# Query weights of a pair in six TensorE instructions, and tokens normalised two steps ahead

### Which function is being tuned?

```python
xn = layernorm(x)                                   # x: 8 x 512 x 256
# attention, 16 heads: 128 plain and 64 rotated query columns each
q = rmsnorm(xn @ q_a_w.T, q_a_ln_w) @ q_b_w.T       # 192 latent columns -> 16 x (128 + 64)
kv_a = xn @ kv_a_w.T                                # 64 latent + 64 rotated key columns
kv = rmsnorm(kv_a[..., :64], kv_a_ln_w) @ kv_b_w.T  # 16 x (128 keys + 128 values)
# rotate q_rope and k_rope, causal softmax, mix the values
s = out @ o_w.T
# 8 experts, each on 64 tokens of every batch entry, 256 -> 1024 -> 256
g = silu(gelu(xe @ w1 + b1) @ w2 + b2)
return x + s * g
```

### What was edited?

The `query` job makes four matmuls and two transposes where it made twelve instructions: the last 64 latent columns of a pair's weights are loaded twice, side by side, so that one product fills all 128 output rows; the rotated rows of two heads stand in the two halves of the partitions and are turned by one transpose of 128x128, into columns of the bank that are not adjacent. The weights of a pair come in eight transfers instead of four. The tokens have two buffers after the normalisation; statistics, roots and normalisation stand four, three and two steps ahead of the `norm` jobs (three, two and one before), and those jobs three steps later. At the start the jobs take five different banks, both statistics come ahead of both normalisations, and ScalarE loads the Gelu table first and splits two tiles of weights between its copies. Some loads change places in the queue. The split activations have three buffers instead of four.

```diff
     x_in = sb("x_in", [P, 2, UNIT, DIM])
-    xn = sb("xn", [P, UNIT, DIM])
-    stats = sb("stats", [P, UNIT, 6])
+    xn = sb("xn", [P, 2, UNIT, DIM])
+    stats = sb("stats", [P, 2, UNIT, 6])
     mean_var = sb("mean_var", [P, 2, UNIT, 2])
...
     kv_ln = sb("kv_ln", [P, KV_LORA])
-    wqn = sb("wqn", [P, 2, 2, Q_LORA])
-    wqr = sb("wqr", [ROPE, 2, 2, Q_LORA])
+
+    wqn = sb("wqn", [P, 2, 2, 2 * P])
+    wqr = sb("wqr", [P, 2, 2 * P])
     wkv = sb("wkv", [P, 2, 2, 2, KV_LORA])
...
     gelu = sb("gelu", [P, 2, CAP * BATCH])
-    act_h = sb("act_h", [P, 4, CAP * BATCH], FP32R)
-    act_l = sb("act_l", [P, 4, CAP * BATCH], FP32R)
+    act_h = sb("act_h", [P, 3, CAP * BATCH], FP32R)
+    act_l = sb("act_l", [P, 3, CAP * BATCH], FP32R)
     z = sb("z", [P, TILES, DIM])
...
     LAG = 2
-    GAINS, SMALL = 4, 5
+    GAINS, PAIR_LOADS = 4, 16 * 8
...
-        first = 2 * FT * (q // HALVES - 1) + 4 + 4 * (q % HALVES)
+        first = 2 * FT * (q // HALVES - 1) + 7 + 4 * (q % HALVES)
         timed += [(first + 2 * k, ("norm", (q, k))) for k in range(KD)]
...
     step_of = {job: s for s, job in timed}
-    home_of = [WORK[n % len(WORK)] for n in range(len(jobs))]
+    home_of = [(5, 6, 7, 4, 3)[n] if n < FIRST else WORK[n % len(WORK)] for n in range(len(jobs))]
+
+    behind = [max((m for m in range(n) if home_of[m] == home_of[n]), default=None) for n in range(len(jobs))]
     freed = [sum(job[0] not in BY_SCALAR for job in jobs[:n + 1]) for n in range(len(jobs))]
...
-    STATS_AT, ROOT_AT, NORM_AT = norm_steps(3), norm_steps(2), norm_steps(1)
+    STATS_AT, ROOT_AT, NORM_AT = norm_steps(4), norm_steps(3), norm_steps(2)
     GAIN_AT = {step_of["query", p] - 3: p for p in range(PAIRS)}
...
                 sp.dma_start(wo_in[:, odd], o_rows[:, :, p * 2 * VDIM:(p + 1) * 2 * VDIM]).then_inc(s_pair[odd], 16)
-                sp.dma_start(wqn[:, odd], q_b_rows[0:NOPE, heads]).then_inc(s_pair[odd], 16)
-                sp.dma_start(wqr[:, odd], q_b_rows[NOPE:QK, heads]).then_inc(s_pair[odd], 16)
+                for to, cols in ((slice(0, Q_LORA), slice(0, Q_LORA)), (slice(Q_LORA, 2 * P), slice(P, Q_LORA))):
+                    sp.dma_start(wqn[:, odd, :, to], q_b_rows[0:NOPE, heads, cols]).then_inc(s_pair[odd], 16)
+                    for hh in range(2):
+                        sp.dma_start(wqr[hh * ROPE:(hh + 1) * ROPE, odd, to], q_b_rows[NOPE:QK, 2 * p + hh, cols]) \
+                            .then_inc(s_pair[odd], 16)
                 sp.dma_start(wkv[:, odd], kv_b_rows[:, heads]).then_inc(s_pair[odd], 16)
...
             for e in range(EXPERTS):
+                if 3 <= e < PAIRS - 2:
+                    load_pair(e + 2)
                 if e + 2 < EXPERTS:
...
                     load_x(e + 4)
+                if e < 3:
+                    load_pair(e + 2)
+                if e in (0, 2):
                     load_x(e + 5)
-                if e + 2 < PAIRS:
-                    load_pair(e + 2)
                 if e in (1, 3, 5):
...
-            for n in range(FIRST):
+            act.wait_ge(s_const, 3)
+            act.activation(keep["warm"][:, :], keep["minus_half"][:, 0:1], ACT.Gelu)
+            for n in range(KD):
                 take(n)
-            act.activation(keep["warm"][:, :], keep["minus_half"][:, 0:1], ACT.Gelu)
-            for k in range(FT):
+            for k in range(2):
+                split_w1(0, k)
+            for n in range(KD, FIRST):
+                take(n)
+            for k in range(2, FT):
                 split_w1(0, k)
...
                 for b in range(UNIT):
-                    ins = dve.bn_stats(stats[:, b, :], x_in[:, q % 2, b, :])
+                    ins = dve.bn_stats(stats[:, q % 2, b, :], x_in[:, q % 2, b, :])
                 ins.then_inc(s_stats, 1)
                 dve.wait_ge(s_stats, q + 1)
                 for b in range(UNIT):
-                    ins = dve.bn_aggr(mean_var[:, q % 2, b, :], stats[:, b, :])
+                    ins = dve.bn_aggr(mean_var[:, q % 2, b, :], stats[:, q % 2, b, :])
                 ins.then_inc(s_var, 1)
 
             def normalise(q):
-                if q > 0:
-                    dve.wait_ge(s_work, number["norm", (q - 1, KD - 1)] + 1)
+                if q >= 2:
+                    dve.wait_ge(s_work, number["norm", (q - 2, KD - 1)] + 1)
                 dve.wait_ge(s_var, q + 1)
                 dve.wait_ge(s_rstd, q + 1)
                 for b in range(UNIT):
-                    ins = dve.tensor_scalar(xn[:, b, :], x_in[:, q % 2, b, :], mean_var[:, q % 2, b, 0:1],
+                    ins = dve.tensor_scalar(xn[:, q % 2, b, :], x_in[:, q % 2, b, :], mean_var[:, q % 2, b, 0:1],
                                             rstd[:, q % 2, b:b + 1], ALU.subtract, ALU.mult)
...
-            statistics(0)
-            normalise(0)
-            statistics(1)
-            normalise(1)
+            for q in range(HALVES):
+                statistics(q)
+            for q in range(HALVES):
+                normalise(q)
             for n in range(FIRST):
...
                 ps = bank[home_of[n]]
-                if n >= len(WORK):
-                    pe.wait_ge(*left(n - len(WORK)))
+                if behind[n] is not None:
+                    pe.wait_ge(*left(behind[n]))
                 if kind == "norm":
...
                     for b in range(UNIT):
-                        ins = pe.transpose(ps[:, b * P:(b + 1) * P], xn[:, b, k * P:(k + 1) * P], ident[:, :])
+                        ins = pe.transpose(ps[:, b * P:(b + 1) * P], xn[:, q % 2, b, k * P:(k + 1) * P], ident[:, :])
                 elif kind == "turn":
                     if at > 0:
                         pe.wait_ge(s_work, number["output", at - 1] + 1)
-                    pe.wait_ge(s_pair[at % 2], 64 * (at // 2 + 1))
+                    pe.wait_ge(s_pair[at % 2], PAIR_LOADS * (at // 2 + 1))
                     for hh in range(2):
...
                     odd = at % 2
-                    pe.wait_ge(s_pair[odd], 64 * (at // 2 + 1))
+                    pe.wait_ge(s_pair[odd], PAIR_LOADS * (at // 2 + 1))
                     pe.wait_ge(s_gain, at + 1)
-                    for i, rows, out_rows in ((0, slice(0, P), slice(0, P)), (1, slice(P, Q_LORA), slice(0, 64)),
-                                              (1, slice(P, Q_LORA), slice(64, P))):
+                    for i in range(2):
+                        cols = slice(i * P, (i + 1) * P)
                         for hh in range(2):
                             c = i * PW + hh * HW
-                            pe.matmul(ps[out_rows, c:c + KV_LORA], wqn[:, odd, hh, rows], wkv[:, odd, hh, 0, :],
-                                      start=True, stop=True)
-                            turned = ps[out_rows, c + KV_LORA:c + HW]
-                            if out_rows.start == 0:
-                                ins = pe.transpose(turned, wqr[:, odd, hh, rows], ident[0:ROPE, 0:ROPE])
-                            else:
-                                ins = pe.matmul(turned, wqr[:, odd, hh, rows], ident[0:ROPE, 0:ROPE], start=True,
-                                                stop=True)
+                            pe.matmul(ps[:, c:c + KV_LORA], wqn[:, odd, hh, cols], wkv[:, odd, hh, 0, :], start=True,
+                                      stop=True)
+                        turned = ps[:, i * PW:(i + 1) * PW].rearrange("p (h c) -> p h c", h=2)[:, :, KV_LORA:]
+                        ins = pe.transpose(turned, wqr[:, odd, cols], ident[:, :])
                 elif kind == "output":
...
-                                ins = pe.matmul(ps, a[:, (FT * e + j) % 4, cols], w[:, j, :],
+                                ins = pe.matmul(ps, a[:, (FT * e + j) % 3, cols], w[:, j, :],
                                                 start=(j == 0 and i == 0 and t % 2 == 0),
```

More of the change, by code:

```diff
@@ L347, in gain @@
                 pool.wait_ge(s_gains, 16 * GAINS)
-                pool.wait_ge(s_pair[p % 2], 64 * (p // 2 + 1))
+                pool.wait_ge(s_pair[p % 2], PAIR_LOADS * (p // 2 + 1))
                 w = wkv[:, p % 2].rearrange("p h v r -> p (h v) r")
@@ L508, in _ @@
                 dve.wait_ge(s_gelu, s + 1)
-                if s >= 4:
-                    dve.wait_ge(s_down, s - 3)
-                dve.tensor_copy(act_h[:, s % 4, :], gelu[:, s % 2, :]).then_inc(s_act_h, 1)
+                if s >= 3:
+                    dve.wait_ge(s_down, s - 2)
+                dve.tensor_copy(act_h[:, s % 3, :], gelu[:, s % 2, :]).then_inc(s_act_h, 1)
                 dve.wait_ge(s_act_h, s + 1)
-                dve.tensor_tensor(act_l[:, s % 4, :], gelu[:, s % 2, :], fp(act_h[:, s % 4, :]),
+                dve.tensor_tensor(act_l[:, s % 3, :], gelu[:, s % 2, :], fp(act_h[:, s % 3, :]),
                                   ALU.subtract).then_inc(s_act, 1)
```

### What did one profiled run look like?

One profiled execution on the slowest core, in us unless ns is written; L12 is line 12 of the kernel. 1 busy time (PEld: TensorE's weight loads), 2 busy tenths in 40 slices (PEclk: granted clock), 3 DMA queues, 4 the chain that ended last, 5 costly groups with the idle time before them and its releaser, 6 DMA issues.

```text
span 1059.1 us, 26448 instructions
## 1 busy us (share of the span) xinstructions
PE 995.4 (94%) x9287; PEld 888.4 (84%) x9287; DVE 888.9 (84%) x2298; ACT 776.6 (73%) x2072; POOL 594.2 (56%) x761
## 2 busy tenths in 40 slices
PE   3799998999799999999999999999999999999985
PEld 3688887788679899889889998998898899889875
DVE  4777766665579999999999999999999999999984
ACT  3244443442499888888899888988888888888882
POOL 3223323221288758866876886586678749765420
PEclk9899998999799999999999999999999999999997
DMA  9447362730246875788788679767766876767785
GB/s 302 152 151 214 121 187 96 210 105 21 69 76 113 170 140 107 144 163 134 124 141 178 109 124 182 133 122 134 159 127 131 172 133 113 144 122 140 138 152 109
DMA packets 401587, 147.35 MB, mean 139 GB/s; under 512 B 343728, under 2 KB 395312, under 8 KB 401456
## 3 DMA queue, kind: packets, MB, share of 16 engines
q1 hardware_dynamic: 400544, 145.27, 66.0%
q10 hardware_dynamic: 912, 0.39, 0.1%
HBM read 44.96 MB, written 16.78 MB: 58 GB/s over the span
## 4 chain that ended last, share of the span: by engine, by line
PE 62%; DVE 6%; ACT 3%; issue 2%; POOL 1%; DMA 0%; POOLq 0%; DVEq 0%; SPq 0%
PE bank L1054 33%; PE bank L1086 13%; PE bank L1140 9%; PE bank L1092 5%; DVE split L1040 3%; PE bank L1096 2%; DVE probs L1012 1%; ACT probs L953 1%; ACT split L962 1%; PE bank L1072 0%; ACT q_tok L936 0%; PE bank L1075 0%; PE bank L1074 0%; DMA sin<-in_sin_table 0%; POOL q_tok L789 0%
## 5 line engine op out<-in xcount | busy, mean ns | idle before, releaser
L953 ACT ACTIVATE probs<-probs,neg_max 128x128 f32<-128x128 f32 (+3 forms) x512 | 291.0, 568 | 42.5 <-DVE neg_max L1012 40.0
L1012 DVE CUSTOM_DVE_ANT_0 probs<-bank,mask 128x128 f32<-128x128 f32 (+3 forms) x512 | 248.6, 486 | 50.7 <-PE bank L1054 40.7
L1040 DVE SCALAR_TENSOR_TENSOR split<-probs,split 128x768 f16<-128x768 f32 (+1 forms) x256 | 274.8, 1074 | 0.0
L1054 PE MATMUL bank<-keyt_h,qt_h 128*128 128x256 f32 (+2 forms) x512 | 193.7, 378 | 15.9 <-DVE neg_max L1012 15.0
L783 POOL TENSOR_TENSOR q_turn<-q_tok,cos 128x256 f32<-128x256 f32 x124 | 119.9, 967 | 150.2 <-ACT q_tok L936 135.3
L962 ACT ACTIVATE split<-probs 128x768 f16<-128x768 f32 (+1 forms) x256 | 189.2, 739 | 0.0
L1054 PE MATMUL bank<-keyt_h,qt_l 128*128 128x256 f32 (+2 forms) x512 | 166.4, 325 | 0.0
L1054 PE MATMUL bank<-keyt_l,qt_h 128*128 128x256 f32 (+2 forms) x512 | 165.7, 324 | 0.0
L1140 PE MATMUL bank<-lat,turned 128*128 128x64 f16 x3840 | 135.5, 194 | 3.1 <-issue 3.1
L1140 PEld LDWEIGHTS bank<-lat,turned 128*128 128x128 f16 x3840 | 120.5, 98 | 10.1 <-issue 4.5
L356 POOL TENSOR_TENSOR w_l<-w_in,w_h 128x256 fp32r<-128x256 f32 x64 | 49.5, 781 | 140.8 <-ACT w_h L396 140.7
(11 more groups left out here) (131 smaller groups left out, 2472.5 us busy)
## 6 DMA issues: line engine op xcount, KB each, us to landing
w_in<-in_L_ffn_w SPq DMA_DIRECT2D x16, 1024.0 KB, 5.6
xs<-xt_scratch SPq DMA_DIRECT2D x16, 512.0 KB, 4.9
x_in<-in_L_attn_hidden_states SPq DMA_DIRECT2D x8, 512.0 KB, 5.5
xt_scratch<-xt_h SPq DMA_DIRECT2D x8, 512.0 KB, 7.2
xt_scratch<-xt_l SPq DMA_DIRECT2D x8, 512.0 KB, 6.3
z_scratch<-z SPq DMA_DIRECT2D x16, 256.0 KB, 3.4
turned<-split SPq DMA_TRANSPOSE x256, 3.4
gate<-z_scratch SPq DMA_DIRECT2D x8, 512.0 KB, 4.6
```

The lines of the kernel that those rows point to most:

```text
L953: act.activation(span, span, ACT.Exp, scale=-1.0, bias=neg_max[:, t:t + 1], accum_out=sums[:, h % 2, t:t + 1]).then_inc(s_probs, 1)
L1012: dve.tensor_tensor_reduce(out=probs[:, h % 2, home(t)], in0=score_bank[s % 2][:, 0:N], in1=mask[:, SEQ - N:SEQ], scale=-SCALE, scalar=-NE ...
L1040: dve.scalar_tensor_tensor(split[:, h % 2, 1, cols], probs[:, h % 2, cols], P_SCALE, split[:, h % 2, 0, cols], ALU.mult, ALU.subtract).the ...
L1054: ins = pe.matmul(ps, a, w, start=(first and i == 0), stop=(last and i == 2))
```

### How fast was the old version?

| what | value |
|---|---|
| median of 3 runs | 1064.37 us (1059.95 to 1064.91) |
| the profiled execution, its own time | 1060.9 us |
| its span | 1059.1 us |
| TensorE busy, matmul / weight load | 94% / 84% of the span |
| VectorE, ScalarE, GpSimd busy | 84%, 73%, 56% |
| mean granted clock of TensorE | 0.977 of full speed |

### Faster or slower?

The kernel now needs 3.3% less time.

The changed kernel takes 1026.67 us (median of 4 runs, 1025.53 to 1027.82) where the kernel before, run beside it, took 1062.16: a ratio of 0.967, 95% interval 0.963 to 0.972. The profiled execution took 1025.53 us, its span is 1023.7.

The account below looks back on a forecast made before the run. The prediction took TensorE to set the pace in the expert stage, about 40 to 262 us. Gains of 12 + 5 + 4 + 3 = 24 us, taken as 22, gave 1,042 us, between 1,031 and 1,053.

Parts of the forecast that it names:

- the 5.67 us wait at 38 us: TensorE's gap where VectorE also splits the first expert's weights; with its statistics later, about 4 us should return.
- Query jobs: Expert stage: 3.0 us per pair at 0.25 us an instruction falls to 1.5; eight pairs give back about 12 us.
- The later waits: TensorE after 60 us: earlier normalising removes 3.7 us for xn, and earlier loads perhaps 1.8 for pair weights; 5 us.
- The 2 us taken off the sum: Sum of 24 us cut to 22, since later waits may grow when the matmuls shrink.
- The start: Before the first product at 20.04 us: reordered work gains perhaps 4 us, VectorE in the first steps keeps one; 3 us.
- The forecast way to the other side: Pair weights in eight narrow-row transfers: 4 us waits in eight pairs, 32 us, time about 1,072 us; slower given 0.02.
- Three activation buffers bring no wait: Expert stage: no wait, since the product that frees a buffer is issued before the product that fills it.

### Why the forecast gain was too small

The direction was right, and so was the mechanism as far as it went: TensorE sets the pace in the expert steps, and what leaves its queue there leaves the end. The main cause of the 35.5 us: TensorE spends 15.9 us less in query jobs, 9.1 us less in waits behind the start, loses 6.7 us less to half clock, and is 5.5 us ahead from the start (as it stands at the Gelu of step 4). That makes 37.2 us, and the last Gelu of the first stage starts 37.4 us earlier, at 220.5 instead of 257.9 us; the rest of the span was 2.0 us longer, inside the spread of the traced runs. The forecast had 12 for the query jobs, 4 and 5 for the waits, 3 for the start, nothing for the clock, and took 2 off. Its 9 us for the waits came out as a sum only because two errors cancel: 5.7 went at the third unit and 3.4 later.

- **Step that failed most: a wait was priced at its length or less, and the clock behind it at nothing.** The sum took 4 us for the 5.67 us wait at 38 us and 5 for the later ones, and had no term for the clock, though the profile before showed 0.90 to 0.93 of it in four stretches. In three stretches of that trace the granted clock is 0.50, 1.2 GHz, and full around them: it fell during the 5.67 us wait, 0.7 us behind the 2.72 us wait, and once 0.4 us behind a query job with no wait before it. The three cost about 6.7 us, and the changed kernel has none before its second stage. From the Gelu of step 4 to that of step 6 the changed kernel takes 6.7 us instead of 15.5: of these 8.8 us, 5.67 are the wait, 2.6 the clock, and the rest four transposes that now stand later; the forecast had 4. The Trainium skill, "TensorE: Matmul & The Clock Gate", section "HAM oscillation — how this bites in real kernels", says that waits between bursts of matmuls bring the clock back to half. The trace agrees: over all runs the twelve waits among the expert steps that came with a fall were 2.71 to 5.67 us long, and the longest that did not was 2.13. The fall behind a query job had no wait before it, and that section does not tell of such a one.
- **Query jobs: 12 us forecast, 16 measured.** The forecast took 0.25 us for each of twelve instructions as their price, multiplied, and came to 1.5 us for the new job. With the query part alone the kernel took 1047.09 us, 16 less than before, and a job 0.93 us instead of 2.92. Most of the price lay in the alternation of products with turns of 64 rows: put into the otherwise changed kernel, the same twelve instructions with products first and turns behind took 1.62 us a job and 1029.6 us in all, against 1041.1 in alternation. The Trainium skill, "TensorEngine Tiling (Array Packing)", section "Key Properties", says that a change of tiling mode drains TensorE; the trace agrees in that changes cost time, 0.16 us each here on average (1.30 us for eight). Making the narrow products full-width, a part of the change, is worth only 0.14 us a job.
- **The later waits: 5 us forecast, 3.4 measured.** Of 5.5 us, 2.1 were left. But the lead is worth more than the trace before could show: with one step of lead put back into the changed kernel TensorE waits 18.2 us for normalised tokens, the clock falls three times, and the kernel takes 1049.8 us, 23 more. Of the 18.2 us, 12.5 stand at the second unit of each pair of experts, whose jobs moved from step 8 to step 11 of the sixteen and did not wait at step 8 before; a faster TensorE alone, with the new query in the kernel before, brought the waits for tokens only from 9.4 to 11.1 us. So the later steps need the longer lead; no run puts the one step of lead together with the old steps and the new query and start. The later steps count too: with the old ones and the long lead TensorE waits 2.90 us for the third unit, the clock falls behind it, and the last Gelu comes 5.6 us later. The 2 us taken off the sum for later waits that might grow did not come.
- **The start: 3 us forecast, 5.9 measured** at the first Gelu and 5.5 at step 4, so VectorE's work in the first steps held back next to nothing. Of the 5.9 us 4.7 are the earlier first product, 15.37 instead of 20.04 us. The other 1.2 are its pace and were luck: products of 512 columns, 0.43 us apart here before, were 0.23 apart in the changed kernel's trace, but 0.43 apart again in five of the eleven traced kernels with the new start, whose first Gelu came at 18.2 to 18.8 us. With the start alone the kernel took 1056.85 us, 6.0 less; its trace has the slow pace, is 4.5 us ahead at step 4, and lacks the fall of the clock at 95 us.
- **The loads were no danger, but their order counted.** The forecast way to the other side, eight loads that hold TensorE up, did not come: with the query and its eight loads alone the longest wait for them was 0.7 us. With the old order of loads put back into the changed kernel it was 3.5 us once, the clock fell behind it, and the kernel took 1033.5 us, 6.8 more; the forecast had no more than the 1.8 us wait of the kernel before for it.
- **Three activation buffers bring no wait,** as forecast. Of 35.5 us that VectorE idles before that copy, 35.3 end with the Gelu. The group of the copy in the changed kernel, 0 to 225 us (busy, mean ns, then idle before and what ended it):

```profile
L525 DVE CAST act_h<-gelu 128x512 fp32r<-128x512 f32 x64 | 30.9, 483 | 35.5 <-ACT gelu L453 35.3
```

What stays open: why, with the old query job in alternation, one job out of eight was followed by a fall of the clock without a wait in three traces, and none in the fourth. The runs show where it fell, not what decides it.

### What carries over to other kernels?

Price a wait of TensorE with the half-clock stretch behind it: where the granted clock of a stretch is below 1, look in which 2 us it fell and what stood before, since taking away the wait gives back both (5.67 and about 2.6 us here). Put small TensorE instructions of one form together before making them fewer: the alternation of forms cost 1.3 us of 2.9, and reordering alone gained 11.5 us (1041.1 to 1029.6). When the engine that sets the pace gets faster, or its jobs move to other steps, what feeds it may need more lead: the one-step lead that cost 9.4 us of waits before cost 11.1 with the faster job alone, and 18.2 with all the other changes in place.

### What did the runs show of the hardware?

The clock fell to half with TensorE busy throughout, 0.7 us behind a block of 2.9 us in which products and turns alternated, and it stayed there for 3.4 us (83.1 to 86.5 us of the changed kernel with the old query job). At the start of the kernel before, products ran at half pace (0.43 us apart) for 2.7 us in a stretch whose granted clock reads 1.00, so that column misses what the distance between starts shows. The two rows in the timeline of TensorE of the kernel before:

```profile
20.60 0.63 PE L615 MATMUL bank<-xt_h,w_l 128*128 128x512 f32 x1
21.03 0.63 PE L615 MATMUL bank<-xt_l,w_h 128*128 128x512 f32 x1
```

Narrow products into the two halves of a bank's partitions cost no more than full ones that fill both: eight narrow passes took 0.38 us to the next start, four full ones 0.39. The rows in the timeline of TensorE of the changed kernel with the narrow products:

```profile
34.34 0.55 PE L585 MATMUL bank<-wkv,wqn 128*128 128x64 f32 x4
34.73 0.28 PE L592 MATMUL bank<-ident,wqr 128*128 128x128 f32 x1
34.94 0.45 PE L589 MATMUL bank<-wkv,wqn 128*64 128x64 f32 x8
35.32 0.33 PE L592 MATMUL bank<-ident,wqr 128*128 128x128 f32 x1
```
